# The w products of a selective scan on GpSimd, its states kept by a maximum over one element, and its four batch rows written out

## What was changed

GpSimd makes w of the next unit, one channel group after each of its state products 2, 6, 10 and 14; before the first of the four it waits until dt, xs and sz of that unit have landed. VectorE makes w of the very first unit only. The last column of a state is kept by a maximum over an axis of one element in place of a copy. The batch loops of GpSimd, ScalarE, TensorE and VectorE are written out four times; the loop of SyncE stays.

```diff
--- before.py
+++ after.py
@@ -1288,7 +1288,7 @@
 TURN_SLOTS = 16
 LATE = 7
 BEHIND = 2
-GATE_AT, WEIGH_AT = 2, 8
+GATE_AT, WEIGH_AT, WEIGH_EVERY = 2, 2, 4
 SKIP_AT = 4
 
 
@@ -1326,6 +1326,7 @@
         diag_made = sem("diag_made")
         w_done, input_done, decay_done, scanned, kept = (sem(n) for n in ("w_done", "input_done", "decay_done", "scanned", "kept"))
         turned, h_T_done, added, gated = (sem(n) for n in ("turned", "h_T_done", "added", "gated"))
+        passed = sem("passed")
         rows_loaded, cols_turned, cols_done, col_done = (sem(n) for n in ("rows_loaded", "cols_turned", "cols_done", "col_done"))
 
         c_rows = hb[0:N_ST].rearrange("p s c t -> p (s c t)")[:, 0:B * S].rearrange("p (b t) -> p b t", b=B)
@@ -1399,7 +1400,13 @@
                                pattern=[[-1, P]], channel_multiplier=1).then_inc(const_made, 1)
 
             pool.wait_ge(cols_turned, 1)
-            with pool.Fori(0, B) as b:
+            def weigh(b, i, c):
+                if c == 0:
+                    pool.wait_ge(in_loaded[i % 2], 48 * (b * (UNITS // 2) + i // 2 + 1))
+                    pool.sem_inc(passed, 1)
+                pool.tensor_tensor(w[:, i % 2, c], dt[:, i % 2, c], xs[:, i % 2, c], ALU.mult).then_inc(w_done, 1)
+
+            def turn(b, last=False):
                 for i in range(UNITS):
                     pool.wait_ge(w_done, (unit_no(b, i) + 1) * GROUP)
                     for n in range(N_ST):
@@ -1410,6 +1417,12 @@
                         pool.tensor_tensor(hb[:, n % STATE_SLOTS], w[:, i % 2],
                                            b_all[:, i // 2, n].unsqueeze(1).broadcast_to([P, GROUP, CHUNK]), ALU.mult)\
                             .then_inc(input_done, 1)
+                        c, rest = divmod(n - WEIGH_AT, WEIGH_EVERY)
+                        if rest == 0 and 0 <= c < GROUP and not (last and i == UNITS - 1):
+                            weigh(*back(b, i, ROWS)[:2], c)
+
+            for b in range(B):
+                turn(b, last=b == B - 1)
 
         @block.scalar
         def _(act):
@@ -1445,9 +1458,8 @@
                         if not first or i or r >= LATE:
                             scale(*back(b, i, r - LATE))
 
-            turn(0, first=True)
-            with act.Fori(1, B) as b:
-                turn(b)
+            for b in range(B):
+                turn(b, first=b == 0)
             for r in range(ROWS, ROWS + LATE):
                 scale(*back(B - 1, UNITS - 1, r - LATE))
 
@@ -1506,9 +1518,8 @@
                             for q in range(done, min(done + 2, r - BEHIND + 1)):
                                 add(b, i, *divmod(q, BLOCKS))
 
-            turn(0, first=True)
-            with pe.Fori(1, B) as b:
-                turn(b)
+            for b in range(B):
+                turn(b, first=b == 0)
             for r in range(ROWS, ROWS + BEHIND):
                 add(*back(B - 1, UNITS - 1, r - BEHIND))
 
@@ -1531,14 +1542,11 @@
 
                 dve.wait_ge(scanned, place(b, i, n + 1, 0) + 2)
                 if i < 2:
-                    dve.tensor_copy(state[:, i * GROUP:(i + 1) * GROUP, n], hb[:, n % STATE_SLOTS, :, CHUNK - 1]).then_inc(kept, 1)
-
-            def weigh(b, i, c):
-                if c == 0:
-                    dve.wait_ge(in_loaded[i % 2], 48 * (b * (UNITS // 2) + i // 2 + 1))
-                dve.tensor_tensor(w[:, i % 2, c], dt[:, i % 2, c], xs[:, i % 2, c], ALU.mult).then_inc(w_done, 1)
-
-            def turn(b, first=False, last=False):
+
+                    dve.tensor_reduce(state[:, i * GROUP:(i + 1) * GROUP, n], hb[:, n % STATE_SLOTS, :, CHUNK - 1:],
+                                      AX, ALU.max).then_inc(kept, 1)
+
+            def turn(b, first=False):
                 for i in range(UNITS):
                     for r in range(ROWS):
                         n, c = divmod(r, GROUP)
@@ -1554,15 +1562,12 @@
                             keep(b, i - 1, N_ST - 1)
                         if n == GATE_AT and (not first or i):
                             gate(*back(b, i, -ROWS)[:2], c)
-                        if n == WEIGH_AT and not (last and i == UNITS - 1):
-                            weigh(*back(b, i, ROWS)[:2], c)
-
+
+            dve.wait_ge(in_loaded[0], 48)
             for c in range(GROUP):
-                weigh(0, 0, c)
-            turn(0, first=True)
-            with dve.Fori(1, B - 1) as b:
-                turn(b)
-            turn(B - 1, last=True)
+                dve.tensor_tensor(w[:, 0, c], dt[:, 0, c], xs[:, 0, c], ALU.mult).then_inc(w_done, 1)
+            for b in range(B):
+                turn(b, first=b == 0)
             for c in range(GROUP):
                 gate(B - 1, UNITS - 1, c)
```

## The computation

```python
# b: batch 4, d: channels 1024, n: states 16, l: time 1024
A = -exp(A_log)
def step(h, inp):
    u_t, dt_t, B_t, C_t = inp
    dA = exp(dt_t[:, :, None] * A[None])
    h = h * dA + (dt_t * u_t)[:, :, None] * B_t[:, None, :]
    y = einsum('bdn,bn->bd', h, C_t)
    return (h, y)
y = scan(step, 0, (x, delta, Bm, Cm))
y = (y + x * D[None, :, None]) * silu(z)
```

## Baseline

| what | value |
|---|---|
| median of 3 runs | 4830.65 us (4829.8 to 4840.78) |
| the profiled execution's own time | 4822.39 us |
| its span | 4820.9 us |
| busy over the span: PE, DVE, ACT, POOL | 83%, 62%, 47%, 42% |
| busy in 2900 to 3200 us, in the scan: PE, DVE, ACT, POOL | 248.15, 297.15, 260.66, 244.37 of 300 us |
| granted TensorE clock in that stretch | 0.93 |

### Its profile

The page is one execution under the profiler, slowest core; times in us unless marked ns, Lnnn a source line. Parts: engine busy times, 40 slices in busy tenths (PEclk is TensorE's granted clock), DMA queues, the critical chain, the costliest instruction groups (busy, mean ns, idle before and its releaser), DMA issues. The chain is left out here.

```text
span 4820.9 us, 66046 instructions
## 1 busy us (share of the span) xinstructions
PE 4005.4 (83%) x21463; PEld 2626.7 (54%) x21463; DVE 3000.9 (62%) x4185; ACT 2277.2 (47%) x4056; POOL 2001.0 (42%) x968
## 2 busy tenths in 40 slices
PE   8999999999959999799995588888888888794661
PEld 3444444444437777565652467666666667583220
DVE  2553554544442222347778899999999999485115
ACT  1332332323422222244553589889889889231210
POOL 4331331323002222002223688888788788430230
PEclk8999999999979999899997799999999999897885
DMA  3122221130130000322221421231231210565997
GB/s 114 45 54 62 71 60 47 54 88 27 32 120 27 26 35 27 108 78 98 101 80 73 136 79 62 71 105 36 71 105 36 71 71 10 189 223 178 309 314 230
DMA packets 186794, 448.65 MB, mean 93 GB/s; under 512 B 18208, under 2 KB 19872, under 8 KB 185984
## 3 DMA queue, kind: packets, MB, share of 16 engines
q1 hardware_dynamic: 164016, 376.33, 23.2%
q0 software_dynamic: 18256, 60.19, 4.4%
q10 hardware_dynamic: 4224, 8.39, 0.5%
HBM read 266.31 MB, written 127.94 MB: 82 GB/s over the span
## 5 line engine op out<-in xcount | busy, mean ns | idle before, releaser
L1410 POOL TENSOR_TENSOR sc_hb<-sc_w,sc_b_all 128x2048 f32<-128x2048 f32 x256 | 1166.9, 4565 | 247.5 <-PE sc_turn L1477 231.2
L1477 PE MATMUL sc_turn<-sc_ident,sc_hb 128*128 128x128 f32 x4096 | 686.5, 292 | 238.1 <-ACT sc_h_T L1428 100.4
L1438 ACT ACTIVATE sc_decay<-sc_dt,sc_a_neg 128x512 f32<-128x512 f32 x1024 | 747.1, 730 | 162.5 <-DVE sc_hb L1548 147.0
L1428 ACT ACTIVATE sc_h_T<-sc_turn,sc_c_col 128x512 f32<-128x512 f32 x1024 | 737.7, 721 | 17.2 <-PE sc_turn L1477 15.6
L1477 PEld LDWEIGHTS sc_turn<-sc_ident,sc_hb 128*128 128x128 f32 x4096 | 466.6, 146 | 454.2 <-ACT sc_h_T L1428 333.0
L1483 PE MATMUL sc_y_acc<-sc_ident,sc_h_T 128*128 128x128 f32 x4096 | 624.2, 281 | 0.0
L1548 DVE TENSOR_TENSOR_SCAN sc_hb<-sc_decay,sc_hb 128x512 f32<-128x512 f32 x512 | 598.8, 1209 | 26.7 <-ACT sc_decay L1438 19.6
L1548 DVE TENSOR_TENSOR_SCAN sc_hb<-sc_decay,sc_state,sc_hb 128x512 f32<-128x512 f32 x512 | 609.7, 1262 | 0.1
L1483 PEld LDWEIGHTS sc_y_acc<-sc_ident,sc_h_T 128*128 128x128 f32 x4096 | 500.8, 146 | 0.1
L340 ACT ACTIVATE at_probs<-at_sc_T 128x512 f32<-128x512 f32 (+3 forms) x768 | 319.3, 501 | 272.7 <-PE at_sc_T L430 222.8
L517 DVE TENSOR_REDUCE at_part_max<-at_misc 128x1 f32<-128x512 f32 (+3 forms) x512 | 288.1, 588 | 107.8 <-PE at_misc L399 52.0
(11 more groups left out here) (257 smaller groups left out, 7018.9 us busy)
## 6 DMA issues: line engine op xcount, KB each, us to landing
ex_w<-in_w SPq DMA_DIRECT2D x32, 1536.0 KB, 9.4
sc_b_all<-bc_d SPq DMA_DIRECT2D x32, 1024.0 KB, 12.0
ex_w<-in_w SPq DMA_DIRECT2D x32, 768.0 KB, 12.7
at_q_st<-at_high SPq DMA_DIRECT2D x128, 128.0 KB, 3.4
sz_d<-fr_sz SPq DMA_DIRECT2D x64, 256.0 KB, 2.0
xs_d<-fr_xs SPq DMA_DIRECT2D x64, 256.0 KB, 2.1
dt_d<-fr_soft SPq DMA_DIRECT2D x64, 256.0 KB, 2.1
sc_dt<-dt_d SPq DMA_DIRECT2D x16, 1024.0 KB, 5.1
```

The costliest lines, as they stand in the source:

```text
L1410: pool.tensor_tensor(hb[:, n % STATE_SLOTS], w[:, i % 2], b_all[:, i // 2, n].unsqueeze(1).broadcast_to([P, GROUP, CHUNK]), ALU.mult)\
L1428: act.activation(h_T[:, (n * BLOCKS + k) % TURN_SLOTS], turn_b[k % 2][:], ACT.Copy, scale=c_col[:, i // 2, k, n:n + 1]).then_inc(h_T_done, 1)
L1438: act.activation(decay[c % 2][:], dt[:, i % 2, c], ACT.Exp, scale=a_neg[:, i % 2 * GROUP + c, n:n + 1]).then_inc(decay_done, 1)
L1477: last = pe.transpose(turn_b[k % 2][:, c], hb[:, n % STATE_SLOTS, c, k * P:(k + 1) * P], ident[:])
```

## Expected

VectorE, 99% busy, was taken to bound the scan; +297 (pause for inputs) +25 (gain not had) -150 (products and copy waits off VectorE) -5 (loop ends) = +167 us, so about 5000 us, range 4940 to 5065.

## Timing with the edit

Change in run time: +3.6%.

The changed kernel takes 5007.07 us (5002.68 to 5017.23, 4 runs) against 4830.23 us of the kernel before in the same session (4827.03 to 4840.78): a ratio of 1.0365, 95% interval 1.0343 to 1.0388. It is slower by 3.65%. Its profiled execution took 5005.33 us, with a span of 5003.8 us and a mean granted TensorE clock of 0.905.

What follows compares the result with a forecast made beforehand.

Steps and rivals of the forecast that it cites:

- maximum in place of the copy: VectorE's state copies in the scan: 60 of their 79.0 us is waiting, which a maximum of about 0.15 us avoids.
- batch rows written out: Batch loops written out: the loop ends that go give back about 5 us.
- w off VectorE, its inputs already there: 64 products of dt and xs leave VectorE, 90.4 us less; 25 us of the gain is not had.
- the pause for the inputs: GpSimd waits behind state product 2 for the next unit's inputs; VectorE loses 21 us in each of 14 units, 297 us.
- VectorE bounds the scan before: In the scan VectorE hardly rests, busy 99% from 2900 to 3200 us; time it is rid of shortens the whole.
- The copies' time is mostly waiting beside GpSimd: VectorE's state copies take 79.0 us, of which 19 us is work and 60 us is waiting beside GpSimd's work.
- The pause of each unit: Gate, store, load landing at 3337.8, w product 1.2 us, state product 4.6 us: VectorE resumes at 3343.6, not 3322.5.
- GpSimd and VectorE are so close that 25 us of the gain is lost: GpSimd at 78 us a unit and VectorE at about 79 cost some 1.5 us a unit of the gain, 25 us.
- The ends of the loops: The loop ends that go with the batch loops give back about 5 us.
- The way to about 4700 us: Products already ahead hide most of GpSimd's wait, so the 150 us off VectorE rule: about 4700 us; faster had chance 0.06.
- The way to 5060 us: The maximum on VectorE waits as the copy does, so the time is 5060 us; no chance of its own given.

## Afterwards

### Why the prediction was right, and which of its terms were off

The main cause of the 3.65%: on GpSimd the first w product of the next unit stands right behind state product 2, and it has to wait there for the loads of that unit. They can't start before VectorE, at its own state 2, has gated the previous unit and the result has been stored, as that result lies where they go. GpSimd waits 341.5 us in all before w products, VectorE 300.8 us for GpSimd. With the w products at states 8, 10, 12 and 14 and nothing else changed the kernel took 4673.18 us in place of 5007.07, and GpSimd's wait before them was 0.0. With them at 4, 7, 10 and 13 the wait was 204.9 us and the time 4887.61 us. So the place of the wait is shown to be the cause, and the work of the products on GpSimd is not.

Two more kernels part the terms. "Maximum alone" is the kernel before with nothing but the copy replaced (4761.13 us). "W back on VectorE" is the changed kernel with its w products on VectorE at state 8 again (4750.51 us). "W late" is the one above with the w products behind states 8, 10, 12 and 14. An interval is the time from one store of a unit's result to the next.

Point by point, by the end of the scan stage, where the kernels can be compared term by term:

| term | forecast us | measured us | from which kernels |
|---|---|---|---|
| maximum in place of the copy | -60 | -54.9 | before; with the maximum alone |
| batch rows written out | -5 | -21.2 | maximum alone; changed with w back on VectorE |
| w off VectorE, its inputs already there | -90 and +25 | -81.3 | changed with w back on VectorE; changed with w late on GpSimd |
| the pause for the inputs | +297 | +328.0 | changed with w late on GpSimd; changed |
| sum, to the end of the scan | +167 | +170.6 | |
| behind the scan | 0 | +12.3 | the two spans |

These ends also carry what lies ahead of the scan, since its first state product does not start at the same time: at 2686.94 us before, 2689.12 with the maximum alone, 2686.04 with w back on VectorE, 2684.22 with w late and 2686.14 after. Counted from that start the four terms are -57.1, -18.1, -79.5 and +326.1 us, and their sum is +171.4.

- VectorE bounds the scan before: right. It was busy 99% of a stretch there, and the maximum alone, which takes work from no other engine, moved the end of the scan by 54.9 us.
- The copies' time is mostly waiting beside GpSimd: right. Their median was 147 ns, their longest 3760 ns, and such a copy ends together with GpSimd's state product (both at 3151.2 us); the longest maximum is 140 ns. The Trainium skill, SBUF — State Buffer, section "Who interferes with whom", says that VectorE and GpSimd share a pair of ports as an exclusive lock, which a copy in a fast mode can need, and which on trn2 a `tensor_reduce` never does; the rows agree, though no run here shows the ports themselves.
- The pause of each unit (gate, store, load, w product, state product): right in mechanism, too small in size, because it was priced at VectorE's pause. The links were right: the store of the last gate to the start of the w product took 15.0 us (3497.34 to 3512.31), forecast 15.1, and VectorE paused 20.75 us, forecast 21. But after the change GpSimd sets the pace, and its wait is longer. It begins at the end of state product 2 (3489.1 us), 8.2 us before the last gate ends. From the first store at 2791.11 us to the last two at 4203.28 GpSimd is busy 1085.27 us and waits the remaining 326.9 for loads, 23.4 us an interval. With w late the same 14 intervals take 1092.95 us, with GpSimd busy 1079.10. So an interval is 100.9 us in place of 78.1: 22.8 us more and not 21, 319 us in all. The other 8.8 us of the term lie before the first store (2791.11 against 2782.34). Here the scan starts 1.9 us later, and GpSimd waits 5.70 us in the first unit too, as the inputs of the second, although loaded ahead, had not landed either; the forecast had counted 14 waits and not 15. TensorE's granted clock falls in the pause (0.50, then 0.85 before it is 1.00 again), but GpSimd waits only 2.6 us for TensorE in the whole scan, so no loss by it shows there; whether it moves the gate was not isolated.
- "GpSimd and VectorE are so close that 25 us of the gain is lost": this step failed. GpSimd's work of a unit is 16 x 4.56 + 4 x 1.28 = 78.1 us and with late w the interval between stores is 78.1 us, so GpSimd is full, as forecast. But VectorE's own need was put at 79 us a unit, and it is 77.7 (busy 1088.19 us in the 14 intervals with w late), so the two fit together. The forecast also took all 64 products off VectorE, 90.4 us; four of them, the first unit's, stay there. The 60 that leave took 88.2 us with w back on VectorE, and without them the scan ended 81.3 us sooner: 7 us of the gain were lost, not 25.
- The ends of the loops: mis-sized. 5 us were forecast, with no row behind them; the measured term is 21.2 us, or 18.1 counted from the start of the scan. Two intervals that were 9.3 us longer than the others with loops, 18.6 us, are all of that. In the first of them ScalarE stands 5.96 us at "issue" (it waits for nothing that the profile shows) and TensorE 1.69 and 1.91 us soon after; in the second it is 5.01, then 2.40 and 1.69. The other engines of the ring wait for these two. The Trainium skill, Runtime: NRT & Kernel Launch, section "Instruction fetch mechanics", says that a taken branch to a page of code that isn't at hand stops the engine for a fetch; the wait at "issue" where the loop goes back agrees, but that it is a fetch was not measured.
- The way to about 4700 us, that state products already made ahead hide most of the wait: right to set it aside. VectorE has little more than state 2 left to scan when GpSimd stops, and of GpSimd's 23.21 us it still paused 20.75. With the first w product behind state product 8 nothing is left to hide, as the inputs are in place before GpSimd comes to them.
- The way to 5060 us, that the maximum waits as the copy does: it does not, its longest is 140 ns.

The forecast of 5000 us was 7 us from the median, but measured against forecast its terms in the scan were off by +5, -16, -16 and +31 us, which happen to cancel to +4, and the 12.3 us behind the scan were not forecast at all. So that the number came so near is in part luck. That the change is slower is not: the pause alone, +328 us, is twice the other terms together.

### What to carry to other kernels

When work moves to an engine that runs ahead of the others, look up when its inputs come free, not only what it costs: a wait in that engine's order holds back everything behind it, and with a ring of four buffers it is paid by all engines. Place such work late enough that its inputs are there; here moving its first part six states later turned 3.65% slower into 3.3% faster. Price a wait from the trace before as "last release, store, load, product", each by its row; for the pause of VectorE that sum was right to 1 us. But then ask which engine will have no slack, and take the wait of that one: here it was GpSimd's 23.4 us, and not VectorE's 21.

### What the runs showed of the hardware

- Where the loops of ScalarE and TensorE went back, the ring lost 9.3 us each time, with 5.96 and 5.01 us at "issue" on ScalarE alone.
- The w products on VectorE hid the same kind of wait as the copies: in the kernel before their mean is 1416 ns, but their median 666 ns and their longest 3896 ns (64 products of 128x512 fp32). The long one in each unit ends 0.55 us behind the end of a state product (one runs from 3085.53 to 3089.42, the state product ends at 3088.87), so it starts to work when GpSimd is done. About half of the 90.4 us that were to leave VectorE was such a wait. On GpSimd such a product took 1277 ns, and the longest 1313.
- The part of the program behind the scan, which no kernel here changed, took from 711.6 us (maximum alone) to 750.5 us (w products behind states 4, 7, 10 and 13). By the SyncE timelines the difference lies between the first load of the experts' weights and the first load of the final layer norm (333.8 us and 369.9 us in these two), with the DMA engines more than 90% busy in most of it. Why it differs between kernels was not looked into; it is as large as the smaller terms above, which is why these are read at the end of the scan.
